# Sorting the tokens of a mixture of experts by expert, so that only chosen experts are multiplied

**Trace summary.** How to read it: one execution, slowest core, us unless ns; L and a number is a source line. 1 busy time by engine, 2 the same in 40 slices (tenths; PEclk the granted TensorE clock), 3 DMA queues, 4 the chain that set the end, 5 groups by cost and what they waited for, 6 DMA issues and landing times.

```text
span 1521.3 us, 35298 instructions
## 1 busy us (share of the span) xinstructions
PE 1370.5 (90%) x14164; PEld 1016.5 (67%) x14164; DVE 985.9 (65%) x2376; ACT 939.9 (62%) x1667; POOL 723.3 (48%) x619
## 2 busy tenths in 40 slices
PE   2499799999999999999999999999999999999987
PEld 0267667677676767767676776767677676767655
DVE  3376867576666757766675766767577666767541
ACT  1884667566766756676675657667566766753332
POOL 3533435636264562626556353645626265432353
PEclk7598999999999999999999999999999999999999
DMA  3000000000000000000000000000000000000000
GB/s 103 15 1 9 8 9 9 16 9 16 1 14 11 9 16 3 21 1 9 16 9 16 8 12 5 14 10 8 16 3 21 2 8 9 8 8 9 9 7 8
DMA packets 31459, 18.46 MB, mean 12 GB/s; under 512 B 4928, under 2 KB 30912, under 8 KB 31040
## 3 DMA queue, kind: packets, MB, share of 16 engines
q1 hardware_dynamic: 30000, 15.58, 3.8%
q10 hardware_dynamic: 1296, 0.63, 0.2%
HBM read 12.00 MB, written 4.19 MB: 11 GB/s over the span
## 4 chain that ended last, share of the span: by engine, by line
PE 64%; ACT 25%; DVE 5%; issue 4%; POOL 1%; DMA 0%; ACTq 0%; POOLq 0%; DVEq 0%
ACT decay L535 21%; PE up_ps L1044 17%; PE work L1031 13%; PE scan_ps L930 10%; PE scan_ps L950 10%; PE y_ps L969 6%; DVE scan_ps L720 2%; PE work L976 2%; ACT L522 1%; DVE state L729 1%; PE work L1006 1%; PE work L1016 1%; PE work L1023 1%; PE work L1003 1%; PE work L1009 1%
## 5 line engine op out<-in xcount | busy, mean ns | idle before, releaser
L535 ACT ACTIVATE decay<-dt,neg_a 128x256 f32<-128x256 f32 x1024 | 537.7, 711 | 0.6 <-DVE dt L813 0.3
L720 DVE TENSOR_TENSOR scan_ps<-scan_ps,state 128x512 f32<-128x512 f32 x512 | 332.9, 694 | 258.1 <-PE scan_ps L930 257.4
L489 POOL TENSOR_TENSOR acc<-acc,scaled 128x512 f32<-128x512 f32 x128 | 163.1, 1274 | 516.7 <-DVE scaled L744 513.2
L544 ACT ACTIVATE hid<-up_ps 128x512 f32<-128x512 f32 x288 | 167.4, 596 | 345.5 <-PE up_ps L1044 345.1
L729 DVE TENSOR_SCALAR state<-scan_ps 128x512 f32<-128x512 f32 x512 | 329.9, 685 | 24.7 <-PE scan_ps L950 24.3
L1044 PE MATMUL up_ps<-h_t,wu_sb 128*128 128x512 f32 x576 | 306.4, 659 | 32.2 <-ACT hid L544 32.2
L930 PEld LDWEIGHTS scan_ps<-ident,decay 128*128 128x128 f32 x2048 | 244.6, 146 | 131.7 <-issue 88.1
L930 PE MATMUL scan_ps<-ident,decay 128*128 128x128 f32 x2048 | 287.7, 283 | 19.4 <-ACT decay L535 13.3
L1031 PE MATMUL work<-wd_sb,hid 128*128 128x128 f32 x2304 | 285.1, 277 | 4.6 <-DVE scaled L744 3.9
L950 PE MATMUL scan_ps<-dtx_tok,b_rows 32*128 32x128 f32 x4096 | 259.1, 297 | 32.4 <-DVE scan_ps L720 29.8
L1031 PEld LDWEIGHTS work<-wd_sb,hid 128*128 128x128 f32 x2304 | 272.7, 194 | 12.2 <-issue 5.5
(11 more groups left out here) (119 smaller groups left out, 1017.4 us busy)
## 6 DMA issues: line engine op xcount, KB each, us to landing
x_in<-in_x SPq DMA_DIRECT2D x64, 64.0 KB, 2.0
x_res<-in_x SPq DMA_DIRECT2D x64, 64.0 KB, 2.0
out_y<-acc SPq DMA_DIRECT2D x64, 64.0 KB, 1.7
wu_sb<-in_wu SPq DMA_DIRECT2D x1, 1152.0 KB, 7.6
wd_sb<-in_wd SPq DMA_DIRECT2D x1, 1152.0 KB, 9.9
hid<-in_wmod ACTq DMA_DIRECT2D x1, 384.0 KB, 5.4
x_in<-in_x SPq DMA_DIRECT2D x16, 16.0 KB, 1.9
in_w_sb<-in_in_w SPq DMA_DIRECT2D x1, 128.0 KB, 2.3
```

The lines of the kernel that those rows point to most:

```text
L489: nc.gpsimd.tensor_tensor(acc[:, :, :], acc[:, :, :], scaled[:, e % 2, :].rearrange("p (j d) -> p j d", j=NT), ALU.add).then_inc(acc_step, 1)
L535: nc.scalar.activation(decay[:, tokens, n], dt[:, tokens], ACT.Exp, scale=neg_a[:, n:n + 1]).then_inc(decay_made[half], 1)
L544: nc.scalar.activation(hid[:, e % HBUF, f, :], up_ps[f][:, :], ACT.Gelu).then_inc(gelu_done[f], 1)
L720: nc.vector.tensor_tensor(half_of(i), half_of(i), rows_of_state(k + 1, i), ALU.mult).then_inc(decayed, 1)
```

**Starting point.**

- median of the timed runs: 1,519.81 us
- the profiled execution, its own time and its span: 1,523.24 us, 1,521.3 us
- TensorE matmul busy: 1,370.5 us (90%)
- VectorE, ScalarE, GpSimd busy: 985.9 (65%), 939.9 (62%), 723.3 us (48%)
- moved by DMA: 18.46 MB, mean 12 GB/s
- chain that ended last, by engine: PE 64%, ACT 25%, DVE 5%, issue 4%
- last read-out of the scan to the end: 1,432.6 to 1,521.3 us

**Computes.**

```python
def step(state, inp):                       # 256 steps in a row, batch 32, D=128, N=32
    x_t, dt_t, B_t, C_t = inp
    A_bar = jnp.exp(dt_t[:, :, None] * A[None])
    B_bar = dt_t[:, :, None] * B_t[:, None, :]
    state = jnp.clip(state * A_bar + B_bar * x_t[:, :, None], -10.0, 10.0)
    return (state, jnp.einsum('bn,bdn->bd', C_t, state))
...
probs = jax.nn.softmax(xt @ Wg, axis=-1)    # T tokens, E=8 experts
topv, topi = jax.lax.top_k(probs, 2)
topv = topv / jnp.sum(topv, axis=-1, keepdims=True)
cw = jnp.zeros((T, E), x.dtype).at[jnp.arange(T)[:, None], topi].set(topv)
h = _gelu(jnp.einsum('td,edf->tef', xt, Wu))        # D=128, F=256
y = jnp.einsum('tef,efd->ted', h, Wd)
moe = jnp.einsum('ted,te->td', y, cw)
shared = _gelu(xt @ W1) @ W2
return (shared + moe).reshape(B, S, D)
```

**Patch.** Each chunk's tokens are copied, once for each of their two experts, into a DRAM buffer of 2,048 rows in which every expert's rows start at a multiple of 128: at most 16 tiles of 128 rows, each of one expert. VectorE works out each row's place (a count by two small matmuls, then running sums) and each tile's expert; GpSimd scatters with 8 indirect DMAs. The sync engine reads the tile's expert into a register and loads that expert's weights (256 KB) for each of the 16 tiles, and loads the rows in four batches of 512. TensorE transposes a batch, multiplies it up and down, ScalarE copies it out, and it goes back to a second DRAM buffer, from which GpSimd gathers with 8 indirect DMAs. VectorE weights and adds the two halves. The shared network stays as it was. The last two batches, the gather and the store are in a sixth stage, one round later, so there is one round more at the end. The places of the other products and of the decays in the round are moved as well.

```diff
-HBUF = 3
+HBUF = 2
+BATCHES, PER = 4, 4
+SLOTS = BATCHES * PER * P
+SHARED = BATCHES
...
-UP_AT = (1, 2, 3, 6, 7, 8, 11, 12, 13)
-DECAYS_AT = [(15, 1, 1, 0, 9), (0, 1, 0, 9, 17), (1, 1, 0, 17, 19), (5, 1, 0, 19, 26), (6, 1, 0, 26, N),
-             (8, 0, 1, 0, 7), (9, 0, 1, 7, 17), (10, 0, 1, 17, 28), (11, 0, 1, 28, N)]
-EXP_TABLE_AT = (5, 8, 15)
+UPS = [(0, "moe", 2), (1, "moe", 3), (2, "ffn", SHARED), (10, "ffn", 0), (11, "ffn", 1)]
+DECAYS_AT = [(15, 1, 1, 0, 14), (5, 1, 0, 14, 23), (6, 1, 0, 23, N),
+             (8, 0, 1, 0, 7), (9, 0, 1, 7, 15), (12, 0, 1, 15, 23), (13, 0, 1, 23, N)]
+EXP_TABLE_AT = (5, 12)
...
 WORK = [
+    (0, "a", "prep", "xc"), (0, "b", "moe", "turnx3"),
+    (1, "a", "prep", "turn_next"), (1, "b", "ffn", "rank"),
+    (2, "a", "prep", "xc_next"), (2, "b", "moe", "down2"),
     (3, "a", "post", "turn_y"), (3, "b", "scan", "c1"),
     (4, "a", "prep", "z"), (4, "b", "prep", "dt"),
+    (5, "a", "scan", "dtx1"), (5, "b", "moe", "down3"),
+    (6, "a", "post", "proj"), (6, "b", "ffn", "down4"),
+    (7, "b", "prep", "b"),
+    (9, "a", "ffn", "turnx0"),
+    (10, "b", "ffn", "turnx1"),
+    (11, "a", "prep", "c0"),
+    (12, "a", "prep", "dtx0"), (12, "b", "ffn", "down0"),
+    (13, "b", "ffn", "down1"),
+    (14, "a", "post", "turn2"),
+    (15, "a", "post", "logits"), (15, "b", "norm", "turn"), (15, "b", "ffn", "turnx2"),
 ]
-STAGES = ("norm", "prep", "scan", "post", "ffn")
-LAG = {"norm": -2, "prep": -1, "scan": 0, "post": 1, "ffn": 2}
+STAGES = ("norm", "prep", "scan", "post", "ffn", "moe")
+LAG = {"norm": -2, "prep": -1, "scan": 0, "post": 1, "ffn": 2, "moe": 3}
...
+            def load_weights(m, q):
+                if m < 2 and q >= 1:
+                    sp.wait_ge(work_full, work_count(f"down{m + 2}", q + 2))
+                if m >= 2:
+                    sp.wait_ge(work_full, work_count(f"down{m - 2}", q + 2))
+                for u in range(PER):
+                    s = m * PER + u
+                    e = sp.value_load(expert[0:1, q % 2, s:s + 1], min_val=0, max_val=E - 1)
+                    sp.dma_start(w_batch[:, m % 2, u, :],
+                                 w_ffn[bass.ds(e + 1, 1)].rearrange("o p f -> (o p) f")).then_inc(w_loaded[m % 2], 16)
+            def load_slots(m, q):
+                if m < 2 and q >= 1:
+                    sp.wait_ge(work_full, work_count(f"turnx{m + 2}", q + (2 if m == 1 else 1)))
+                if m >= 2:
+                    sp.wait_ge(work_full, work_count(f"turnx{m - 2}", q + 2))
+                sp.dma_start(xg[:, m % 2, :, :],
+                             slots_in[q % 2][m * PER * P:(m + 1) * PER * P, :].rearrange("(u p) d -> p u d", p=P))\
+                  .then_inc(xg_loaded[m % 2], 16)
+            def store_slots(m, q, c):
+                sp.wait_ge(work_read, work_count(f"down{m}", c))
+                if m < 2 and q >= 2:
+                    sp.wait_ge(gathered, GATHERS * (q - 1))
+                sp.dma_start(slots_out[q % 2][m * PER * P:(m + 1) * PER * P, :].rearrange("(u p) d -> p u d", p=P),
+                             yo[:, m % 2, :, :]).then_inc(yo_stored[m % 2], 16)
...
+                if moe:
+                    store_slots(2, c - 3, c)
+                if ffn:
+                    sp.wait_ge(expert_done, c - 1)
+                    load_weights(0, c - 2)
+                if moe:
+                    store_slots(3, c - 3, c)
+                if ffn:
+                    load_weights(1, c - 2)
+                    sp.wait_ge(scattered, GATHERS * (c - 1))
+                    load_slots(0, c - 2)
+                    load_slots(1, c - 2)
+                if scan:
+                    if c >= 1:
                         sp.wait_ge(x2_step, 3 * c)
                     for t in range(SPT):
                         sp.dma_start(x_res[rows(t), :, :], x_steps[c, t]).then_inc(x_res_loaded, 16)
-                if not isinstance(c, int) or 0 < c + 3 < CH:
+                if ffn:
+                    load_slots(2, c - 2)
+                    load_slots(3, c - 2)
+                if ffn:
+                    store_slots(0, c - 2, c)
+                    load_weights(2, c - 2)
+                if 0 < c + 3 < CH:
                     sp.wait_ge(xn_done, (NT + 1) * (c + 3))
                     load_x(c + 3)
-                if active("ffn", c):
-                    sp.wait_ge(final_step, 2 * (c - 1))
+                if ffn:
+                    store_slots(1, c - 2, c)
+                    load_weights(3, c - 2)
...
+                    if k == 4 and ffn:
+                        q = c - 2
+                        pool.wait_ge(h2_step, 2 * (q + 1))
+                        pool.wait_ge(place_done, q + 1)
+                        if q == 0:
+                            pool.wait_ge(zeroed, 64)
+                        if q >= 2:
+                            pool.wait_ge(xg_loaded[0], 32 * (q - 1))
+                            pool.wait_ge(xg_loaded[1], 32 * (q - 1))
+                        for i in range(TAKES):
+                            for j in range(NT):
+                                nc.gpsimd.indirect_dma_start(
+                                    slots_in[q % 2][:, :],
+                                    bass.IndirectOffsetOnAxis(ap=place[:, q % 2, i * NT + j:i * NT + j + 1], axis=0),
+                                    h2[:, j, :], None).then_inc(scattered, 16)
...
+                    if k == 9 and moe:
+                        q = c - 3
+                        pool.wait_ge(yo_stored[0], 32 * (q + 1))
+                        pool.wait_ge(yo_stored[1], 32 * (q + 1))
+                        if q >= 1:
                             pool.wait_ge(final_step, 2 * q)
-                        nc.gpsimd.tensor_tensor(x2_keep[:, :, :], x2[:, :, :],
-                                                zero_t[:, 0:1].unsqueeze(2).broadcast_to([P, NT, D]), ALU.add).then_inc(kept, 1)
+                        for i in range(TAKES):
+                            for j in range(NT):
+                                nc.gpsimd.indirect_dma_start(
+                                    yg[:, i, j, :], None, slots_out[q % 2][:, :],
+                                    bass.IndirectOffsetOnAxis(ap=place[:, q % 2, i * NT + j:i * NT + j + 1], axis=0))\
+                                  .then_inc(gathered, 16)
...
-                    for e in range(1, EX):
-                        if ffn and read_at(e)[0] == k:
-                            q = c - 2
-                            pool.wait_ge(work_read, work_count(f"down{e}", c))
-                            if e >= 2:
-                                pool.wait_ge(acc_step, E * q + e - 1)
-                            nc.gpsimd.tensor_tensor(acc[:, :, :], acc[:, :, :],
-                                                    scaled[:, e % 2, :].rearrange("p (j d) -> p j d", j=NT),
...
+            def keep_slots(m, c):
+                full(f"turnx{m}", c)
+                n = up_place(m, c + 1) if m == 2 else up_place(m, c)
+                if n >= 1:
+                    act.wait_ge(up_done[FT - 1], n)
+                nc.scalar.activation(xg_t[:, :], work[:, :], ACT.Copy).then_inc(work_read, 1)
...
+            def keep_down(m, c):
+                full(f"down{m}", c)
+                n = 2 * (c - (2 if m < 2 else 3)) + m // 2
+                if n >= 1:
+                    act.wait_ge(yo_stored[m % 2], 16 * n)
+                nc.scalar.activation(yo[:, m % 2, :, :].rearrange("p u d -> p (u d)"), work[:, :],
+                                     ACT.Copy).then_inc(work_read, 1)
...
+                    if k == 5 and scan:
+                        full("dtx1", c)
...
+                    if k == 6 and moe:
+                        keep_down(3, c)
+                    if k == 9 and ffn:
+                        keep_slots(0, c)
+                    if k == 10 and ffn:
+                        gelu(0, c)
+                        keep_slots(1, c)
+                    if k == 11 and ffn:
+                        gelu(1, c)
+                    if k == 12 and prep:
+                        full("dtx0", c)
+                        dtx_half(0, c + 1)
+                    if k == 13 and ffn:
+                        keep_down(0, c)
+                    if k == 14 and ffn:
+                        keep_down(1, c)
+                    if k == 14 and post:
+                        full("turn2", c)
+                        nc.scalar.activation(h2_t[:, :], work[:, :], ACT.Copy).then_inc(work_read, 1)
+                    if k == 15 and norm:
+                        full("turn", c)
+                        nc.scalar.activation(h_t[:, 0:TOK], work[:, :], ACT.Copy).then_inc(work_read, 1)
+                    if k == 15 and ffn:
+                        keep_slots(2, c)
...
+                    if k == 0 and ffn:
                         find_top(c - 2)
-                    if k == 4 and ffn:
-                        route(c - 2)
+                        mark_taken(c - 2)
```

(136 more changed lines are left out.)

348 lines of the change are left out of this document (210 added, 138 removed), and 7 rows, old and new, of the table WORK.

**Forecast.** TensorE's fixed order was taken to bound the kernel. From 1,520 us, about 145 saved in 14 rounds and 30 added at the end gave 1,405 us, with a range of 1,330 to 1,510.

**Outcome.** New time over old: 1.0995, so slower.

The changed kernel takes 1,672.0 us (median of 4 runs, 1,670.29 to 1,676.95) against 1,521.3 us for the kernel before on the same chip: a ratio of 1.0995, with a 95% interval of 1.0964 to 1.1026. It is slower by a tenth. The profiled execution has a span of 1,669.4 us.

What follows compares the result with a forecast made beforehand.

Steps and rivals of the forecast that it cites:

- fewer products save about 10 to 11 us a round: TensorE, rounds with feed-forward work: it loses 14 us a round, of which 10 to 11 are taken as gained.
- The predicted round of 78 to 79 us: Rounds of the changed kernel: 78 to 79 us in 14 rounds, saving about 145 us.
- eight copies for eight GELU calls cancel on ScalarE: ScalarE: eight copies come for eight of the GELU calls of 0.6 us, which cancels.
- a floor of 66 us: Each round: 66 us is the floor set by the scan's own loop and the decay tables.
- TensorE's time is the number of its products times their price: TensorE: of 36.5 us of up and down products a round 20.3 stay; transposes add about 2 us.
- working out the rows' places on VectorE is a small cost of the round: VectorE, step 2: some twenty small dependent instructions in one lump; the next product needs the work tile read afterwards.
- GpSimd's indirect DMAs and the queues are no trouble: GpSimd: 16 indirect DMAs need 20 us for 10 a round, on a half idle engine; DMA queues have room.
- make rounds of 95 us: Rival: in-order queues couple, GpSimd's indirect DMAs hold up VectorE and the scan; kernel 1,630 us; slower has chance 0.15.
- the end grows by 20 to 35 us: End of the kernel: one round more, scatter to gather in series with no scan beside them, 20 to 35 us.

**Why the prediction was wrong.**

The forecast was 1,405 us, a gain of 115 us; measured was a loss of 151 us. The main cause is the order of work on ScalarE. The change moved ten of the 32 decay calls of a half chunk from steps 0 and 1 into lumps at steps 15, 5 and 6, and it gave ScalarE, behind these lumps, copies that empty the one PSUM tile through which all side products go. TensorE then stands in front of that tile, 4.05 us a round ahead of the output projection alone (52.5 us in 14 rounds), and its clock is low behind the waits (0.52 of full speed in the 3.6 us right behind this one; 0.57 in a later stretch of 11.9 us, where the scan's transposes take 1.97 us for 1.04). Moving the nine calls ahead of that copy to an idle place, with one table load more and nothing else, took this wait to 0.7 us and the kernel from 1,672.0 to 1,582.0 us, 90 of the 151 us lost. Putting the same lumps into the kernel before, which sorts nothing, took that from 1,521.7 to 1,575.4 us. With the order mended on the other engines too, the sorting kernel took 1,502.6 us; so the order of work is 169 of the 267 us between the forecast and the measurement, and the rest are costs of the sorting that the forecast put too low.

**That fewer products save about 10 to 11 us a round: nearly right.** The kernel before with five networks instead of nine and no sorting fell from 89.0 to 79.3 us a round, 9.7 us for some 16 us of products, and by 156.6 us in all. The predicted round of 78 to 79 us is nearly that kernel's, and not the changed one's.

**That eight copies for eight GELU calls cancel on ScalarE, and so cost nothing: the step that failed.** The count does cancel: ScalarE is busy 901.9 us in all, for 939.9 before. But a GELU call that comes late delays one product some steps later, while a copy out of the work tile that comes late stops TensorE at once. The prediction weighed ScalarE by its sum and did not go through its queue step by step, though the diff listed the moved calls. It shows even in the first two scan rounds, which have no feed-forward work: 73.6 and 78.0 us for 63.7 and 67.6, a floor of 66 us that the forecast took over unchanged. Moving the nine calls gave back 10.6 of these 20.3 us, and the sorting kernel with the order mended on three engines lost none of them (63.2 and 67.2 us).

**That TensorE's time is the number of its products times their price: wrong at this clock.** TensorE lost 14 us of products a round and only 2 us of busy time (83.8 to 81.9 us), at a granted clock of 0.86 instead of 0.97. Filling the 4.05 us wait with products that nobody needs made the kernel 43 us faster, 1,628.7 us, at a mean clock of 0.906 for 0.844. The Trainium skill, page "TensorE: Matmul & The Clock Gate", section "HAM oscillation — how this bites in real kernels", tells of a kernel in which a wait for data between bursts of matmuls lets the next burst begin at the lower clock. The trace agrees for the long wait (the projection behind it takes 2.07 us for 1.16). The trace also shows a slow stretch behind waits of 0.54 and 0.78 us, which the needless products did not remove (0.71 of full speed for 0.57); what starts that one is open.

**That working out the rows' places on VectorE is a small cost of the round: right in kind, but a larger item than foreseen.** Working them out for the first two chunks only took a round from 95.2 to 92.1 us. The forecast had no number of its own for it; it lay within the 3 to 4 us by which 14 us of products were cut to 10 or 11.

**That GpSimd's indirect DMAs and the queues are no trouble, or else make rounds of 95 us: the rounds came out at 95.2 us, by another way.** With neither scatter nor gather a round took 95.1 us, with the weights loaded once 95.2 us; where ScalarE's order is mended this was not tried. A number that fits a rival does not make the rival true.

**That the end grows by 20 to 35 us: too small.** Behind the last read-out of the scan it is 133.8 us for 88.7, 45 us more. The indirect DMAs are about 25 us of the 133.8 (109.0 us without them), the loads of the weights about 8 (125.6 us with the weights loaded once). How the rest divides between one round more and the chain of loads and products was not measured by itself.

With the order mended on three engines (ScalarE's decay calls spread and its copies put ahead of GELU calls, VectorE's places in four parts, GpSimd's gather in two halves behind the residual) the sorting kernel took 1,502.6 us, 0.9874 of the kernel before. So sorting does pay, but most of the 156.6 us that the missing products are worth goes into its own upkeep: its rounds take 83.4 us for 79.3 in the kernel that only leaves four networks out, and its end, behind the last read-out, 150.5 us for 67.4. The end is the larger part, and nothing here tried to shorten it.

**What to carry to other kernels.**

When a change moves work on an engine that has room to spare, go through that engine's queue step by step and ask what each instruction stands in front of; a copy that frees the one tile that TensorE needs next must not queue behind a lump of work that is needed steps later. Taking work off a busy TensorE opens waits, and the clock may give the saving back; a filled wait is the cheap test for that (it gained 43 us at a wait of 4.05 us, and nothing in two steps without such a wait, though the mean clock rose there from 0.898 to 0.941). Look first at the rounds in which the change does nothing: if they got longer too, a part of the loss is the order and not the new work.

**What the runs showed of the hardware that was not expected.**

- A product in four pieces of 128 columns costs what one of 512 does: at full clock, the up products of a batch with four experts take 1.95 us in 16 passes, those of the shared network 1.96 us in 4 (changed kernel).
- An indirect DMA of 128 rows of 512 bytes occupies GpSimd for 0.97 us, and of eight in a row most follow each other every 1.25 to 1.27 us; where the chain of waits waits for such a transfer it is 3.62 us (the scatter of the last chunk) and 2.53 us (its gather).
- Some of VectorE's small instructions take as long as GpSimd's elementwise one beside them still runs. Timelines of VectorE and GpSimd in the sorting kernel whose first half of the gather stands ahead of the variances (1,555.9 us):

```profile
854.14 0.95 DVE L1075 TENSOR_SCALAR rt<-rt 128x4 f32<-128x4 f32 x1
855.13 0.18 DVE L1077 RECIPROCAL shares<-rt 128x4 f32<-128x4 f32 x1
855.34 0.98 DVE L1079 TENSOR_TENSOR shares<-rt,shares 128x4 f32<-128x4 f32 x1
...
853.77 1.30 POOL L572 TENSOR_TENSOR x<-o,x_res 128x512 f32<-128x512 f32 x1
855.00 1.29 POOL L609 TENSOR_TENSOR h_res<-h,out_b_row 128x512 f32<-128x512 f32 x1
```

The first and the third end where GpSimd's instruction ends (855.1 and 856.3 us); the reciprocal between them, on as many elements, takes 0.18 us although GpSimd's second one is running. In the sorting kernel that gathers in one piece (1,535.1 us) GpSimd issues indirect DMAs at that place, and there the same two take 0.16 us each, from 850.8 us on. The Trainium skill, page "SBUF — State Buffer", section "SBUF: two separate sides", says that VectorE and GpSimd share a pair of ports, which a GpSimd instruction or a VectorE instruction of certain kinds (in a two-port mode, or with two inputs in SBUF) holds to its end while the other stands still. The trace agrees with it for the first and the third; the reciprocal was not held, and no run isolated it.
